# Two small loads on GpSimd's queue, two warm-up matmuls fewer, one VectorE copy moved ahead

## The diff under test

The load of W1 leaves SyncE's queue and that of the columns leaves ScalarE's; both become the first two instructions of GpSimd. TensorE starts with 12 warm-up matmuls instead of 14. VectorE copies the turned piece 1 before it scales tile 4 and not after it.

```diff
-WARM_START, WARM_TOP, WARM_WEIGHT, WARM_DEN, WARM_NUM, WARM_ATT, WARM_NORM = 14, 2, 4, 2, 1, 2, 2
+WARM_START, WARM_TOP, WARM_WEIGHT, WARM_DEN, WARM_NUM, WARM_ATT, WARM_NORM = 12, 2, 4, 2, 1, 2, 2
...
         def _(sp):
             for k in range(0, PIECES, 2):
                 sp.dma_start(xin[:, tiles_of(k), :].rearrange("p t d -> p (t d)"), x[k]).then_inc(x_loaded[k], 16)
-            sp.dma_start(w1t[:], small[:, C_W1:C_W1 + P]).then_inc(s["w1_in"], 16)
             half = PAIRS * CHUNK_W // 2
...
                 act.dma_start(xin[:, tiles_of(k), :].rearrange("p t d -> p (t d)"), x[k]).then_inc(x_loaded[k], 16)
-            act.dma_start(columns[:], small[:, C_COLUMNS:C_ALL]).then_inc(s["columns_in"], 16)
             act.dma_start(gw[:], gate_w).then_inc(s["gate_w_in"], 16)
...
         def _(pool):
+            pool.dma_start(w1t[:], small[:, C_W1:C_W1 + P]).then_inc(s["w1_in"], 16)
+            pool.dma_start(columns[:], small[:, C_COLUMNS:C_ALL]).then_inc(s["columns_in"], 16)
             nc.gpsimd.memset(pool_ones[:], 1.0).then_inc(s["pool_ones_set"], 1)
...
             shift(2)
-            scaled(4)
 
             def turned(k):
                 dve.wait_ge(s["xnt_ps"], k + 1)
                 nc.vector.tensor_copy(xnt[:, piece(k)], ps_xnt[k][:, 0:PW]).then_inc(s["xnt_dve"], 1)
 
             turned(1)
+            scaled(4)
             scaled(6)
```

## The program it belongs to

```python
def reference(x, W1, b1_, W2, b2_, ...):
    xn = layernorm(x)                               # per token, eps 1e-5
    h = tanh(einsum('btd,ed->bte', xn, W1) + b1_)
    s = einsum('bte,oe->bto', h, W2) + b2_
    e = exp(s - max(s, axis=1))
    x = x + cumsum(e * xn, axis=1) / cumsum(e, axis=1)
    xf = layernorm(x)
    # gate: sigmoid(l2norm(xf) @ l2norm(gate_w).T), best 8 of 16, shares sum to 1
    routed = sum over experts of share * (silu(xf @ w_gate) * (xf @ w_up)) @ w_down
    shared = silu(xf @ sw_gate) * (xf @ sw_up) @ sw_down
    return x + routed + shared
```

## Where the time went without the edit

| what | us |
|---|---|
| median of 3 runs (lowest to highest) | 47.83 (47.36 to 48.12) |
| the profiled execution's own time | 47.49 |
| its span on the slowest core, first to last instruction | 45.5 |
| spans of the 8 cores | 44.7 to 45.5 |
| PE busy | 40.2 (88%) |
| DVE busy | 29.5 (65%) |
| POOL busy | 27.5 (61%) |
| ACT busy | 22.3 (49%) |

### Profiler output for the unedited kernel

The page is one execution under the profiler, slowest core; times in us unless marked ns, Lnnn a source line. Parts: engine busy times, 40 slices in busy tenths (PEclk is TensorE's granted clock), DMA queues, the critical chain, the costliest instruction groups (busy, mean ns, idle before and its releaser), DMA issues.

```text
span 45.5 us, 730 instructions; the slowest of 8 cores (44.7 to 45.5 us)
## 1 busy us (share of the span) xinstructions
PE 40.2 (88%) x229; PEld 30.6 (67%) x229; DVE 29.5 (65%) x102; ACT 22.3 (49%) x45; POOL 27.5 (61%) x36
## 2 busy tenths in 40 slices
PE   0999997998999899978999999999999999999400
PEld 0332364996739768718998788778888989899200
DVE  2309898940149899997349999899933955575300
ACT  0066407866019999224029389087805949143100
POOL 4963946094001996752920089999999999990000
PEclk9999999999999999999999999999999999999999
DMA  0199599997200000000000000000000000000060
GB/s 0 38 310 164 113 353 210 292 291 269 100 4 0 0 0 0 22 0 0 0 0 0 0 0 0 0 0 0 0 0 0 0 0 0 14 0 0 5 218 7
DMA packets 1667, 2.74 MB, mean 60 GB/s; under 512 B 336, under 2 KB 1248, under 8 KB 1664
## 3 DMA queue, kind: packets, MB, share of 16 engines
q1 hardware_dynamic: 1056, 2.29, 18.0%
q10 hardware_dynamic: 608, 0.40, 2.7%
HBM read 2.44 MB, written 0.26 MB: 59 GB/s over the span
## 4 chain that ended last, share of the span: by engine, by line
PE 76%; DVE 10%; ACT 3%; issue 2%; POOL 2%
PE bank L630 13%; PE bank L745 9%; PE bank L741 9%; PE bank L742 9%; PE bank L647 5%; PE bank L814 5%; PE bank L788 4%; PE bank L810 4%; PE bank L811 4%; PE bank L653 3%; PE bank L682 3%; DVE att L490 2%; DVE bn L384 2%; POOL rstd L350 2%; PE bank L639 1%
## 5 line engine op out<-in xcount | busy, mean ns | idle before, releaser
L630 PE MATMUL bank<-warm 128*128 128x512 bf16 x29 | 9.9, 478 | 1.1 <-DVE warm L378 1.1
L372 POOL TENSOR_TENSOR h_lo<-hfull,h_hi 128x512 fp32r<-128x512 f32 x7 | 8.9, 1298 | 0.1
L338 POOL TENSOR_TENSOR gu_lo<-gu,gu_hi 128x256 fp32r<-128x256 f32 (+1 forms) x9 | 6.1, 701 | 3.9 <-DVE xw L456 3.9
L741 PE MATMUL bank<-xft_hi,gu_hi 128*128 128x512 f32 (+1 forms) x20 | 7.4, 373 | 0.0
L742 PE MATMUL bank<-xft_hi,gu_lo 128*128 128x512 f32 (+1 forms) x20 | 7.1, 360 | 0.0
L745 PE MATMUL bank<-xft_lo,gu_hi 128*128 128x512 f32 (+1 forms) x20 | 7.0, 365 | 0.0
L630 PEld LDWEIGHTS bank<-warm 128*128 128x128 bf16 x29 | 3.4, 124 | 4.6 <-issue 3.0
L276 ACT ACTIVATE silu<-bank 128x512 f32<-128x512 f32 x8 | 4.8, 595 | 3.1 <-PE bank L745 3.0
L553 DVE TENSOR_TENSOR hfull<-prod,bank 128x512 f32<-128x512 f32 x7 | 4.7, 683 | 2.2 <-PE bank L788 2.2
L280 ACT CAST h_hi<-hfull 128x512 fp32r<-128x512 f32 x7 | 4.2, 618 | 2.0 <-DVE hfull L553 1.9
L548 DVE TENSOR_TENSOR prod<-silu,bank 128x512 f32<-128x512 f32 x7 | 4.8, 685 | 0.1
(11 more groups left out here) (122 smaller groups left out, 77.9 us busy)
## 6 DMA issues: line engine op xcount, KB each, us to landing
gu<-gate_up SPq DMA_DIRECT2D x1, 576.0 KB, 7.7
dn<-down_w SPq DMA_DIRECT2D x1, 576.0 KB, 8.6
gu<-gate_up SPq DMA_DIRECT2D x1, 512.0 KB, 5.0
xin<-x ACTq DMA_DIRECT2D x2, 128.0 KB, 3.1
xin<-x SPq DMA_DIRECT2D x2, 128.0 KB, 2.8
select_f<-pair_select SPq DMA_DIRECT2D x1, 128.0 KB, 8.5
out_t<-result_t ACTq DMA_DIRECT2D x1, 128.0 KB, 2.0
out_t<-result_t SPq DMA_DIRECT2D x1, 128.0 KB, 2.0
```

The source lines that it names most:

```text
L338: nc.gpsimd.tensor_tensor(gu_lo[:, cols], gu[:, cols], word(gu_hi[:, cols]), ALU.subtract).then_inc(s["gu_lo_set"], 1)
L372: nc.gpsimd.tensor_tensor(h_lo[c][:], hfull[c][:], word(h_hi[c][:]), ALU.subtract).then_inc(s["h_lo_pool"], 1)
L630: mm(bank[free][:], warm[:], warm[:].unsqueeze(1).broadcast_to([P, TILES, P]), start=True, stop=True)
L741: mm(out_[:, tokens], gu_hi[:, cols], xft_hi[:, tokens], start=True, stop=False)
```

## On the chip

The kernel now needs 0.66% more time.

The changed kernel takes 48.02 us (median of 11 runs, 47.92 to 50.15) against 47.83 us before. The ratio is 1.0066 with a 95% interval of 1.0038 to 1.0094: slower, by two thirds of a per cent. It was forecast faster, at 47.6 us.

The account below looks back on a forecast made before the run. The prediction took a chain of waits through TensorE's warm-up matmuls, then over PE, DVE and ACT, as the bound, with the last rstd limiting the gain. It summed 47.83 - 0.4 + 0.15 = 47.58 us, forecast as 47.6, range 47.0 to 48.4 us.

Parts of the forecast that it names:

- two issues from GpSimd at 0.9 us: At GpSimd's start, ahead of the constants: two load issues at ScalarE's 0.45 us each, 0.9 us together, would fit its idle time.
- GpSimd's idle time of 1.23 us: On GpSimd before the first rstd at 4.19 us: 1.23 us idle, taken as room for the two load issues.
- The gain of 0.4 us: At TensorE's transposes of piece 3: they enter the chain about 0.4 us earlier than 8.78 us, and the chain passes this on.
- the 0.79 us for two warm-up matmuls: On TensorE at the start: two of 14 warm-up matmuls fewer take 0.79 us from their stretch; not all of it arrives.
- the last rstd: Ahead of VectorE's tiles 6 and 7: untouched by the warm-up, it keeps piece 3 from being turned before 8.26 us.
- The new order on VectorE: On VectorE: copying piece 1 first takes tile 4's 0.34 us from in front of the copy; lets the gain through, adds none.
- The strongest way to the other side: On GpSimd: each issue takes about 1 us, every rstd and piece 3 come some 0.8 us later; kernel about 48.3 us.
- 0.15 us: On GpSimd before the first rstd: 0.15 us set against the gain, in case an issue is dearer and eats the idle time.

## Afterwards

### Why the prediction was wrong

It forecast 47.6 us and a gain of half a per cent; the kernel takes 48.02 us and is slower, by 0.66% (0.38% to 0.94%). The time lies in the range of 47.0 to 48.4, whose upper end allowed for dearer issues and 48.3 us, but it moved the other way.

**The main cause of the slowdown is the move of the two loads to GpSimd's queue.** With them put back, and all else as in the changed kernel, the kernel took 47.50 us, 0.72% faster than before; with the move alone it was 0.74% slower than before. The move costs in two places: inside the span it takes away what the other two edits gain, and outside the span it adds time. The slowest core's span of the changed kernel, 45.7 us, is not longer than that of the kernel before, 45.7 to 45.95 us in four series of runs, so what makes it slower than before is the second place.

1. *It holds the first rstd (GpSimd's power of the variance, with which the first tiles are scaled); this takes the gain.* The step that failed: I priced two issues from GpSimd at 0.9 us, with ScalarE's 0.45 us for one, and set them against GpSimd's idle time of 1.23 us ahead of the first rstd. They push GpSimd's constants back by 1.80 us: the first issue starts 0.5 us later than the first constant did (1.30 against 0.78 us), and the two take 0.75 and 0.54 us. The constants end at 4.79 us, and the first rstd starts at 4.96 us on every core, against 4.08 to 4.58 us before. That this delay is enough was shown without any load: two extra tiles of zeros at GpSimd's start (1.84 us) held rstd at 4.92 us and brought the kernel with 12 matmuls from 0.9928 to 1.0010 of before. With the two large tiles of zeros written at about 12 us instead, rstd started at 4.00 to 4.70 us again.

2. *It adds 0.3 us outside the span.* The prediction had no term for it. The time less the slowest core's span was 2.32 us in the changed kernel and 2.02 us before. It was 2.32 to 2.36 us in all four kernels in which the two loads had left SyncE's and ScalarE's queues, and 1.95 to 2.11 us in all others. Where GpSimd issued two spare loads, at its start or midway, it was 0.15 and 0.16 us more than in the runs of the kernel before beside them, so part of it may come with the loads on GpSimd's queue. The profile has no instruction there, and the cause is open. It accounts for the time of the changed kernel with the zeros written later, 47.99 us, though its spans were as short as those of the kernel with the loads put back.

The two add up: the gain of 0.72%, less the hold's 0.8%, less 0.3 of 47.83 us (0.6%) is 0.7% slower; measured was 0.66%. The first two are uncertain by some 0.4% each, so the close agreement is partly luck.

**The gain of 0.4 us: near in size, with its parts mis-sized.** The 12 matmuls and the new order without the move gave 0.72%, some 0.35 us. But the 0.79 us for two warm-up matmuls, the mean of the 14, was too much: on the slowest core before, the last two started 0.29 and 0.21 us after the one ahead of each, which makes some 0.5 us by my estimate. And the last rstd was not the only thing that came next: in the profiled execution without the move, 12 matmuls bound on two cores, rstd on three, the landing of W1 on two, a late transfer of tokens on one. That execution took 47.48 us, against 47.49 us of the one before, so no trace shows the gain; it appears over six runs against 30, as a shorter span of the slowest core (45.55 against 45.95 us) and of the median core (45.23 against 45.38 us). How it divides between matmuls and order was not tried. That the size came out near 0.4 us is in part luck.

**The new order on VectorE: nearly right.** I gave it no worth of its own. The changed kernel with the old order measured 1.0058 against 1.0066, no difference beyond the intervals; the trace shows 0.1 us (9.28 against 9.18 us for the first product with W2).

**The strongest way to the other side came, but it was half of the cost.** It said 1 us for an issue, rstd 0.8 us late and a time of 48.3 us; measured were 0.75 and 0.54 us, 0.5 us ahead of them, and rstd 0.4 to 0.9 us late. The late rstd alone, without any load moved, left the kernel with 12 matmuls at 1.0010 of before and not slower; the rest came outside the span. I let a cheap issue decide the forecast although no row showed an issue from GpSimd, and took off 0.15 us, a size that no row gives; the hold took the whole gain.

The Trainium skill's page "DMA: Bandwidth & Descriptors", in "Issuing engine by pattern", gives plain loads to SyncE and says that "HWDGE (sync/scalar) is generally faster". The trace agrees on the issue: 0.75 and 0.54 us on GpSimd against 0.45 us on ScalarE. On the landing it shows no such difference: on the slowest core of either kernel W1 landed 4.5 us after its issue from GpSimd and 4.4 us after that from SyncE.

### What to carry to other kernels

An engine's idle time before its first real work is slack only for work whose price on that engine a row shows; a load issued from another engine's queue is not such a row, and here the price was double. Before giving that engine more at the start, put what nobody needs soon (zeros for the second half) behind the work that others wait for: here that alone brought the first rstd back from 4.96 to 4.00 to 4.70 us. And split every time into span and rest: a variant whose spans are shorter can still be slower, and only the split shows where to look.

### What the runs showed of the hardware

- A small VectorE instruction stood still while GpSimd wrote zeros. With the zeros in its way, var_eps (128x2) took 0.89 us on core 2 and ended at 4.81 us, 0.02 us after the last zeros; with the zeros moved away it took 0.17 us. The statistics that started at 3.45 us, beside the same zeros, took their usual 0.43 us; the next ones, which started at 3.99 us behind var_eps, took 0.82 us and ended with it at 4.81 us. The page "SBUF — State Buffer" of the Trainium skill, in "SBUF: two separate sides", says that VectorE and GpSimd share a pair of ports by an exclusive lock, held for a whole instruction, which VectorE takes in a two-port mode, or with two SBUF inputs against a GpSimd instruction that reads SBUF. The trace agrees in that var_eps waited and the statistics ahead of it didn't; which mode var_eps runs in, no run here shows. Here the wait lasted over the end of one GpSimd instruction and through the next.
- GpSimd's first load started at 1.30 us where its first constant started at 0.78 us. Midway, an issue from its queue took the same 0.74 us as at the start.
- Taking two loads from SyncE's and ScalarE's queues went with 0.3 us more outside the span, in four kernels out of four. Spare loads from GpSimd, with those queues left alone, went with 0.0 to 0.16 us, against the kernel before beside them: one midway 0.0, one at the start 0.11, two 0.15 and 0.16.
